# One more tap of the last image's last column fetched by ScalarE's single transfers

## The chip, the cores and the metric

The kernel runs on one core of a Trainium2 chip. The metric is device time of one execution in microseconds, the median of several runs; less is better.

## The reference, cut to what matters

Eight images of 32 x 32 pixels and 64 channels, float32. Two layers, each added to its input after a group normalisation: a diffusion layer (`_L0_conv_ref`, five steps with coefficients from depthwise convolutions and Sobel gradients) and a deformable 3 x 3 convolution (`_L1_conv_ref`). The second layer is where the change lies:

```python
wi = conv(x, w_offset) + b_offset            # 27 values for each pixel
o1, o2, m = split(wi, 3)                     # 9 offsets in y, 9 in x, 9 masks
py, px = o1 + base_y, o2 + base_x            # where each of 9 taps looks
y0, x0 = floor(py), floor(px); dy, dx = py - y0, px - x0
sampled = (v00*(1-dy)*(1-dx) + v01*(1-dy)*dx + v10*dy*(1-dx) + v11*dy*dx) * sigmoid(m)
out = einsum('bkcp,fck->bfp', sampled, filt) # 9 taps x 64 channels -> 64
```

Here v00 to v11 are the four neighbouring pixels of the place that a tap looks at, zero outside of the image.

## The kernel before

**Tiles.** One image is a unit `u` of 128 partitions: 4 sides of 8 columns (`WS` = 8), 32 rows each. A column (`col` = 8u + w, 0 to 63) is one pixel column of each side, so 128 pixels, one on each partition. Column 63 is the last image's last (`LAST`), and `w` = 7 (`FAR_W`) is the last of every image.

**Sampling.** After the first layer, SyncE writes the normalised image to a table in HBM (`write_table`); one entry of the table is 1 KB, the four corner pixels of a place. GpSimd then gathers: for each column one indirect DMA (L606) for each tap, which fetches 128 entries into one of five buffers `pixels`. Before a column's gathers it waits until the column five before has been multiplied (`s_weighted`). For the last column of each image one of nine taps, the ninth, isn't gathered: SyncE reads sixteen addresses at a time from `far_at` into registers (L524) and issues one transfer of 1 KB for each partition (L528) into `far_pixels`, 128 in all; `FAR_TAPS` says how many taps of each image go this way. For the next image it does the first 32 after its table, and the rest after the present image's first group of columns has been stored.

**A column's chain.** VectorE multiplies the entries by the corner weights (L984, `multiply`): the far taps first where there are any, then the gathered ones; the last column's in two parts (`LAST_TAPS`), with the addition of the three columns before it in between. TensorE turns the products with 16 matmuls (`flip0`), ScalarE copies them to SBUF (`copy0`, L1148, 128 x 512), TensorE turns the last pair of taps with 4 matmuls (`flip1`), ScalarE copies them (`copy1`, 128 x 128), and TensorE filters with 10 matmuls (`filt`, L1247). VectorE adds four filtered columns at a time to the image (`add`, L960), SyncE stores them. There is one PSUM bank for turned products and there are two buffers of products, so columns follow one another closely: a multiply waits for the turns of two columns before (`s_part`), `flip0` for the copies of the column before.

**Order.** Every engine's order is written out by hand in lists (`DVE_PIECES`, `ACT_PIECES`, `PE_PIECES`); each engine runs through its list, waiting for semaphores. The next image's first layer is woven between the columns of the present one. At the end, for columns 56 to 63, there is nothing more to weave in, and ScalarE's list is `copy0@56 copy1@56 copy0@57 copy1@57` and so on. In VectorE's list the addition of columns 56 to 59 (`add@14`) stands before the multiply of column 60.

The copies of ScalarE:

```python
def copy_part(col, r):
    if r == 0 and col >= 2:
        act.wait_ge(s_out, col - 1)
    act.wait_ge(s_part, col * len(PARTS) + r + 1)
    a, b = PARTS[r]
    act.activation(sampled_T[:, col % 2, a * P:b * P], turned[:, 0:(b - a) * P], ACT.Copy).then_inc(s_sT, 1)
```

Of the kernel before, what the change touches and what calls it, by code (L numbers as in the profile page):

```python
# [6 lines left out]
P = 128  # L7
UNITS = B
SIDES = P // H
WS = W // SIDES  # L10
# [11 lines left out]
ENTRY = 4 * C  # L22
ENTRIES = B * TY * TX
# [16 lines left out]
TABLE_DMAS = 2 * SIDES  # L40
# [13 lines left out]
LAST = B * WS - 1  # L54
SIDES_OF_C = P // C

LAST_TAPS = ((0, 6), (6, 8))

FAR_TAPS = (1, 1, 1, 1, 1, 1, 1, 1)
FAR_W, FAR_MOST = WS - 1, max(FAR_TAPS)  # L60
FAR_LOADED, FAR_FIRST = 16, 32

FIRST_COLS = 2

# [12 lines left out]
AT_LEFT, AT_ABOVE = (2 * C + WC, AT_Y + WC), (AT_Y + WC, 2 * C + WC)  # L77
AT_OWN = AT_Y + 2 * WC + H
PROD_ALL = AT_OWN + WC

# [52 lines left out]
copy0@43 haloc+6 copy1@43 main2+6 root1+7 main1+7 sig+6 cb0+7 gxs+7 copy0@44 gys+7 copy1@44 log+7 gate0+7 cb1+7  # L135
exp+7 copy0@45 dcopy+7 c0+7 copy1@45 gate1+7 pcopy+7 copy0@46 edgec+7 copy1@46 tR+7 copy0@47 tL+7 tU+7 tB+7 tO+7
tF+7 copy1@47 tC+7 copy0@48 copy1@48 copy0@49 relu+7 copy1@49 copy0@50 copy1@50 squares2+7 root2+7 copy0@51
haloc+7 copy1@51 main2+7 sig+7 copy0@52 copy1@52 copy0@53 copy1@53 copy0@54 copy1@54 copy0@55 copy1@55 copy0@56
copy1@56 copy0@57 copy1@57 copy0@58 copy1@58 copy0@59 copy1@59 copy0@60 copy1@60 copy0@61 copy1@61 copy0@62
copy1@62 copy0@63 copy1@63"""  # L140
PE_PIECES = """
sum1+0 sq1+0 biasm+0 turn+0 gx+0 gy+0 conv0a+0 conv0b+0 conv1a+0 conv0+0 conv1b+0 conv1+0 edge+0 fF+0 fL+0 own+0
stx0+0 fR+0 fC+0 fB+0 sty0+0 fU+0 sto0+0 fO+0 stf1+0 stx1+0 sty1+0 sto1+0 stf2+0 stx2+0 sty2+0 sto2+0 stf3+0
# [90 lines left out]
def build_program(nc, x_in, taps_in, offw_in, filt_in, offb_in, const_in, out_dram):  # L234
# [5 lines left out]
    with ExitStack() as ctx:  # L240
# [102 lines left out]
        s_table = sem("table_written")  # L343
# [122 lines left out]
        def write_side(engine, u, s):  # L466
# [6 lines left out]
            for k in range(2):  # L473
                engine.dma_start(table_y[u, LO - k:LO - k + H, at:at + count,
                                         k * 2 * C:(k + 1) * 2 * C], pairs).then_inc(s_table, 16)

        @block.sync
        def _(sp):
            def load_const(i):
# [33 lines left out]
                for side in range(SIDES) if u else TABLE_SP:  # L513
                    write_side(sp, u, side)

            def fetch_far(u, first, last):
                if first == 0:
                    sp.wait_ge(s_table, 16 * TABLE_DMAS * (u + 1))
                    sp.wait_ge(*emptied(u, "row"))
                    if u >= 2:  # L520
                        sp.wait_ge(s_weighted, (u - 1) * WS)
                for n in range(first, last, FAR_LOADED):
                    tap, p = divmod(n, P)
                    _, at = nc.values_load_multi_w_load_instructions(  # L524
                        far_at[tap:tap + 1, u % 2, p:p + FAR_LOADED], engines=(mybir.EngineType.SP,), min_val=0,
                        max_val=(ENTRIES - 1) * 4 * ENTRY, skip_runtime_bounds_check_because="positions are clipped")
                    for i in range(FAR_LOADED):
                        sp.dma_start(far_pixels[p + i:p + i + 1, u % 2, tap, :].bitcast(u8),  # L528
                                     table_bytes[bass.ds(at[i], 4 * ENTRY)]).then_inc(s_far[u], 16)

            write_table(0)
            fetch_far(0, 0, FAR_TAPS[0] * P)
            for u in range(UNITS):
                if u + 1 < UNITS:
                    write_table(u + 1)
                    fetch_far(u + 1, 0, FAR_FIRST)
                for g in range(GROUPS_U):
                    if g and u + 1 < UNITS:
                        fetch_far(u + 1, FAR_FIRST, FAR_TAPS[u + 1] * P)
                    sp.wait_ge(s_x2, u * GROUPS_U + g + 1)  # L540
                    done = (u, g) == (UNITS - 1, GROUPS_U - 1)
                    store_sides(sp, u, g * COLS, COLS - 1 if done else COLS, range(SIDES))
                    if g == 0 and RING <= u + RING - 1 < UNITS:

                        sp.wait_ge(s_store, 16 * SIDES * (u * GROUPS_U + 1))
                        for i in range(SIDES):
                            load_side(sp, u + RING - 1, i)
# [528 lines left out]
        def _(act):  # L1076
# [79 lines left out]
            for name, n in ACT_ORDER:  # L1156
# [52 lines left out]
                elif name in ("cb0", "cb1"):  # L1209
                    preset_gate(n, int(name[-1]))  # L1210
                elif name[0] == "t":
                    turned_coefficient(n, name[1])
                elif name == "relu":
                    normed_output(n)
                elif name == "haloc":
                    act.wait_ge(s_full, full(n, "halo"))
                    act.activation(xn2[:, WS + 1, :], bank(n, "halo")[:, 0:C], ACT.Copy).then_inc(s_act, 1)
                elif name == "sig":
                    act.wait_ge(s_pos, n + 2)
                    for what, a, b in (("off", 0, WS),) if n else (("offa", 0, FIRST_COLS), ("off", FIRST_COLS, WS)):  # L1220
                        z = bank(n, what)[:, a * OFFS:b * OFFS].rearrange("p (w o) -> p w o", o=OFFS)
                        act.activation(mask[:, a * K2:b * K2].rearrange("p (w k) -> p w k", k=K2), z[:, :, 2 * K2:OFFS],
                                       ACT.Sigmoid).then_inc(s_act, 1)
                    prepare()
                elif name == "sides":

                    act.wait_ge(*emptied(n, "halo"))
                    act.wait_ge(s_cleared, 16 * 3 * B)
                    for side in range(SIDES):
                        if side not in TABLE_SP:  # L1230
                            write_side(act, n, side)
                elif name in ("copy0", "copy1"):
                    copy_part(n, int(name[-1]))
            act.wait_ge(s_x2, UNITS * GROUPS_U + 1)
# [466 lines left out]
```

## Time and profile before

| what | value |
|---|---|
| median of 3 runs | 1265.11 us (1264.94 to 1278.21) |
| the profiled execution, its own time | 1272.82 us |
| its span, first to last instruction | 1270.7 us |
| mean granted clock of TensorE | 0.755 |
| GpSimd busy / TensorE busy / ScalarE busy | 548.2 / 788.3 / 240.5 us |
| gathers (L606) | 568, 947 ns each |
| far transfers (L528) | 1024 of 1 KB, on SyncE's queue |

Times in the rows are microseconds from the start of the span. The times of durations come from the profiled execution, which took 7.7 us longer than the median; the change is compared with the median. Issuing DMAs isn't counted as busy time of an engine; the timeline shows it as rows of the engine's queue (SPq, ACTq).

### The profile page before, as it was taken

How to read it: one execution, taken by the hardware profiler on the slowest of the kernel's cores; microseconds unless marked ns; L12 is line 12 of the kernel's file. 1: busy time of each engine (PE TensorE's matmuls, PEld its weight loads, DVE VectorE, ACT ScalarE, POOL GpSimd, SP SyncE). 2: the span in 40 equal slices, each digit the busy share in tenths (PEclk: the TensorE clock that was granted, in tenths of full speed). 3: DMA queues.
4: the chain of work that ended last, by engine and by line, in shares of the span. 5: the costliest groups of instructions: out<-in, count | busy, mean ns of one | idle time of the engine just before them, and what ended most of it. 6: DMA issues, size and time to landing. Idle time of an engine off the chain costs nothing.

```text
span 1270.7 us, 14534 instructions
## 1 busy us (share of the span) xinstructions
PE 788.3 (62%) x4714; PEld 692.0 (54%) x4714; DVE 534.8 (42%) x901; ACT 240.5 (19%) x471; POOL 548.2 (43%) x589
## 2 busy tenths in 40 slices
PE   8971576657663775847756558647558378460456
PEld 7760475456652674736655457536557267450345
DVE  5820464334740455424634348324365156340113
ACT  5220312221130310321112211303103121110001
POOL 2167033645326525354245452274352553457430
PEclk9975777867976777858868679677798588675568
DMA  4043012322123312332123321232122221233210
GB/s 129 14 115 107 3 52 72 103 73 76 56 72 96 89 41 75 81 90 71 47 68 106 88 76 43 68 108 80 53 72 68 83 81 44 71 105 104 71 56 13
DMA packets 55139, 92.75 MB, mean 73 GB/s; under 512 B 13384, under 2 KB 35480, under 8 KB 55064
## 3 DMA queue, kind: packets, MB, share of 16 engines
q0 software_dynamic: 27264, 74.49, 20.1%
q1 hardware_dynamic: 27064, 16.93, 5.1%
q8 instruction: 38, 0.62, 0.2%
q10 hardware_dynamic: 736, 0.41, 0.1%
q14 instruction: 37, 0.30, 0.1%
HBM read 79.37 MB, written 12.40 MB: 72 GB/s over the span
## 4 chain that ended last, share of the span: by engine, by line
another core or an unknown queue 43%; PE 28%; DVE 12%; issue 8%; ACT 8%; DMA 0%; DVEq 0%; SPq 0%; ACTq 0%
PE banks L1250 16%; PE banks L1247 12%; DVE weighted L984 3%; ACT sampled_T L1148 3%; ACT L1094 1%; DVE prod L855 1%; DVE prod L892 1%; DVE prod L874 1%; DVE prod L854 1%; DVE banks L835 1%; DVE prod L880 1%; ACT coef_T L1136 1%; DVE banks L836 1%; ACT gates L1116 0%
## 5 line engine op out<-in xcount | busy, mean ns | idle before, releaser
L606 POOL DMA_INDIRECT pixels<-table,index x568 | 537.8, 947 | 653.1 <-DVE weighted L984 308.9
L1250 PE MATMUL banks<-const,weighted 128*128 128x128 f32 x1280 | 232.4, 349 | 166.2 <-ACT sampled_T L1148 149.5
L1250 PEld LDWEIGHTS banks<-const,weighted 128*128 128x128 f32 x1280 | 209.0, 191 | 174.8 <-ACT sampled_T L1148 154.4
L1247 PE MATMUL banks<-conv_w,xT 128*128 128x64 f32 (+2 forms) x576 | 128.6, 355 | 163.2 <-issue 150.9
L984 DVE TENSOR_TENSOR weighted<-pixels,banks 128x2304 f32<-128x2304 f32 (+1 forms) x65 | 160.8, 2477 | 160.7 <-remote 91.0
L1247 PEld LDWEIGHTS banks<-conv_w,xT 128*128 128x128 f32 x576 | 106.2, 213 | 185.7 <-issue 166.6
L1148 ACT ACTIVATE sampled_T<-banks 128x512 f32<-128x512 f32 (+1 forms) x128 | 56.0, 437 | 655.6 <-remote 392.5
L1247 PE MATMUL banks<-filt,sampled_T 128*128 128x64 f32 x640 | 114.8, 345 | 66.3 <-ACT sampled_T L1148 59.1
L1247 PEld LDWEIGHTS banks<-filt,sampled_T 128*128 128x128 f32 x640 | 107.2, 256 | 76.6 <-ACT sampled_T L1148 65.8
L1250 PE MATMUL banks<-const,prod 128*128 128x128 f32 x816 | 119.7, 293 | 38.9 <-DVE prod L892 14.8
L1250 PEld LDWEIGHTS banks<-const,prod 128*128 128x128 f32 x816 | 99.0, 153 | 50.6 <-DVE prod L892 16.7
L1032 DVE SCALAR_TENSOR_TENSOR work<-banks,work 128x512 f32<-128x512 f32 x8 | 5.5, 691 | 142.2 <-issue 87.1
L1247 PE MATMUL banks<-xn,const 128*128 128x64 f32 (+2 forms) x238 | 59.2, 397 | 6.2 <-issue 4.3
L1136 ACT ACTIVATE coef_T<-banks 128x512 f32<-128x512 f32 x56 | 32.3, 596 | 99.2 <-PE banks L1250 58.3
L1247 PEld LDWEIGHTS banks<-xn,const 128*128 128x128 f32 x238 | 36.6, 202 | 23.4 <-issue 20.7
L1094 ACT ACT_TABLE_LOAD x33 | 42.3, 1283 | 2.3 <-PEq L1694 1.7
L1247 PEld LDWEIGHTS banks<-off_w,xT 128*128 128x128 f32 x300 | 37.0, 202 | 0.2 <-DVE xT L725 0.2
L1247 PE MATMUL banks<-off_w,xT 128*128 128x81 f32 (+3 forms) x300 | 36.6, 282 | 0.1
L650 DVE TENSOR_TENSOR xc<-x,banks 128x512 f32<-128x512 f32 x8 | 5.5, 686 | 71.7 <-remote 71.3
L1250 PE MATMUL banks<-const,coef 128*128 128x128 f32 x160 | 25.4, 293 | 14.9 <-ACT coef_T L1136 9.6
L1247 PE MATMUL banks<-gates,const 128*128 128x64 f32 (+3 forms) x120 | 32.3, 421 | 0.0
L854 DVE TENSOR_TENSOR prod<-coef_T,banks 128x512 f32<-128x512 f32 x16 | 11.0, 685 | 49.3 <-remote 23.2
(159 smaller groups left out, 743.7 us busy)
## 6 DMA issues: line engine op xcount, KB each, us to landing
far_pixels<-table SPq DMA_DIRECT2D x1024, 1.0 KB
pixels<-table,index POOLq DMA_INDIRECT x568
table<-xn SPq DMA_DIRECT2D x46, 128.0 KB, 3.0
table<-xn SPq DMA_DIRECT2D x16, 144.0 KB, 2.4
x<-x_in SPq DMA_DIRECT2D x30, 64.0 KB, 2.9
out_dram<-x SPq DMA_DIRECT2D x60, 32.0 KB
table<-corner_w SPq DMA_DIRECT2D x16, 70.0 KB
const<-const_in SPq DMA_DIRECT2D x2, 384.0 KB, 3.8
```

The costliest lines, as they stand in the source:

```text
L606: pool.indirect_dma_start(out=pixels[:, col % NB, k, :], out_offset=None, in_=table[0:(u + 1) * TY * TX, :], in_offset=bass.IndirectOffset ...
L835: seq(dve.tensor_tensor(target(m), (c0[:, :], c0_T)[1 - m % 2], target(m), ALU.mult))
L836: dve.tensor_tensor(target(m), (force[:, :], force_T)[1 - m % 2], target(m), ALU.add).then_inc(s_seeded, 1)
L854: dve.tensor_tensor(prod[:, left:left + WC], k[:, TO_LEFT * WC:(TO_LEFT + 1) * WC], h, ALU.mult).then_inc(s_prod, 1)
L855: ins = dve.tensor_tensor(prod[:, right:right + WC], k[:, TO_RIGHT * WC:(TO_RIGHT + 1) * WC], h, ALU.mult)
L874: dve.tensor_tensor(prod[:, at:at + WC], k[:, i * WC:(i + 1) * WC], h, ALU.mult).then_inc(s_prod, 1)
L984: return dve.tensor_tensor(weighted[:, col % 2, :, a:b, :].rearrange("p q k c -> p k q c"), entries.rearrange("p k (q c) -> p k q c", c=C) ...
L1094: act.activation(unused[:, i:i + 1], one, after)
L1136: act.activation(coef_T[:, TURNED_COEF[what], :], bank(u, "t" + what), ACT.Copy).then_inc(s_act, 1)
L1148: act.activation(sampled_T[:, col % 2, a * P:b * P], turned[:, 0:(b - a) * P], ACT.Copy).then_inc(s_sT, 1)
L1247: return pe.matmul(dst, lhsT, rhs, start=start, stop=stop, skip_group_check=True)
L1250: return pe.matmul(dst, data, moved, start=start, stop=stop, is_transpose=True, skip_group_check=True)
```

## The change

The last image's last column has two far taps instead of one: the ninth, which SyncE fetches as before, and the eighth, which was GpSimd's and which ScalarE now fetches, by 128 transfers of 1 KB in eight parts of sixteen (`far0` to `far7`, each with one load of sixteen addresses). A part stands in ScalarE's list behind each `copy1` of columns 54 to 61 and so ahead of the `copy0` of columns 55 to 62. GpSimd gathers seven taps of that column, not eight. The last multiply's second part has one tap instead of two, and the far multiply ahead of its first part has two instead of one. `far_at` and `far_pixels` get room for a second tap. SyncE's own code is only rewritten as shared functions.

```diff
-LAST_TAPS = ((0, 6), (6, 8))
-
-FAR_TAPS = (1, 1, 1, 1, 1, 1, 1, 1)
+LAST_TAPS = ((0, 6), (6, 7))
+
+
+FAR_TAPS = (1, 1, 1, 1, 1, 1, 1, 2)
 FAR_W, FAR_MOST = WS - 1, max(FAR_TAPS)
 FAR_LOADED, FAR_FIRST = 16, 32
+FAR_PARTS = P // FAR_LOADED
...
-haloc+7 copy1@51 main2+7 sig+7 copy0@52 copy1@52 copy0@53 copy1@53 copy0@54 copy1@54 copy0@55 copy1@55 copy0@56
-copy1@56 copy0@57 copy1@57 copy0@58 copy1@58 copy0@59 copy1@59 copy0@60 copy1@60 copy0@61 copy1@61 copy0@62
-copy1@62 copy0@63 copy1@63"""
+haloc+7 copy1@51 main2+7 sig+7 copy0@52 copy1@52 copy0@53 copy1@53 copy0@54 copy1@54 far0+7 copy0@55 copy1@55
+far1+7 copy0@56 copy1@56 far2+7 copy0@57 copy1@57 far3+7 copy0@58 copy1@58 far4+7 copy0@59 copy1@59 far5+7
+copy0@60 copy1@60 far6+7 copy0@61 copy1@61 far7+7 copy0@62 copy1@62 copy0@63 copy1@63"""
...
+        def far_ready(engine, u):
+            engine.wait_ge(s_table, 16 * TABLE_DMAS * (u + 1))
+            engine.wait_ge(*emptied(u, "row"))
+            if u >= 2:
+
+                engine.wait_ge(s_weighted, (u - 1) * WS)
+
+        def fetch_far(engine, engine_type, u, tap, first, last):
+            for p in range(first, last, FAR_LOADED):
+                _, at = nc.values_load_multi_w_load_instructions(
+                    far_at[tap:tap + 1, u % 2, p:p + FAR_LOADED], engines=(engine_type,), min_val=0,
+                    max_val=(ENTRIES - 1) * 4 * ENTRY, skip_runtime_bounds_check_because="positions are clipped")
+                for i in range(FAR_LOADED):
+                    engine.dma_start(far_pixels[p + i:p + i + 1, u % 2, tap, :].bitcast(u8),
+                                     table_bytes[bass.ds(at[i], 4 * ENTRY)]).then_inc(s_far[u], 16)
...
+                elif name[:3] == "far":
+                    far_ready(act, n)
+                    part = int(name[3:]) * FAR_LOADED
+                    fetch_far(act, mybir.EngineType.Activation, n, 0, part, part + FAR_LOADED)
```

## Rows read from the trace of the kernel before

**Rows 1.** The page: the engines' busy time, and the chain that ended last.
```profile
PE 788.3 (62%) x4714; PEld 692.0 (54%) x4714; DVE 534.8 (42%) x901; ACT 240.5 (19%) x471; POOL 548.2 (43%) x589
...
another core or an unknown queue 43%; PE 28%; DVE 12%; issue 8%; ACT 8%; DMA 0%; DVEq 0%; SPq 0%; ACTq 0%
```

**Rows 2.** Timeline of ScalarE: start, duration, what [idle before, releaser].
```profile
1186.29 0.28 ACT L1148 ACTIVATE sampled_T<-banks 128x128 f32<-128x128 f32 x1 [1.20 <-PE banks L1250]
1192.52 0.60 ACT L1148 ACTIVATE sampled_T<-banks 128x512 f32<-128x512 f32 x1 [5.96 <-PE banks L1250]
...
1214.75 0.60 ACT L1148 ACTIVATE sampled_T<-banks 128x512 f32<-128x512 f32 x1 [20.15 <-remote]
...
1222.16 0.60 ACT L1148 ACTIVATE sampled_T<-banks 128x512 f32<-128x512 f32 x1 [5.33 <-issue]
...
1230.99 0.60 ACT L1148 ACTIVATE sampled_T<-banks 128x512 f32<-128x512 f32 x1 [7.21 <-remote]
...
1238.77 0.60 ACT L1148 ACTIVATE sampled_T<-banks 128x512 f32<-128x512 f32 x1 [5.70 <-PE banks L1250]
...
1248.81 0.60 ACT L1148 ACTIVATE sampled_T<-banks 128x512 f32<-128x512 f32 x1 [8.41 <-PE banks L1250]
...
1255.22 0.60 ACT L1148 ACTIVATE sampled_T<-banks 128x512 f32<-128x512 f32 x1 [4.79 <-PE banks L1250]
...
1260.08 0.60 ACT L1148 ACTIVATE sampled_T<-banks 128x512 f32<-128x512 f32 x1 [3.23 <-PE banks L1250]
```

**Rows 3.** Timeline of GpSimd: the ends of its last two runs of gathers.
```profile
1210.84 0.94 POOL L606 DMA_INDIRECT pixels<-table,index  x1 [0.30 <-issue]
1219.38 0.94 POOL L606 DMA_INDIRECT pixels<-table,index  x1 [7.59 <-DVE weighted L984]
...
1228.12 0.95 POOL L606 DMA_INDIRECT pixels<-table,index  x1 [0.30 <-issue]
```

**Rows 4.** SyncE's queue: six stretches' groups of sixteen far transfers; one address load.
```profile
1185.49 5.59 SPq L528 DMA_DIRECT2D far_pixels<-table  x16
...
1192.44 11.61 SPq L528 DMA_DIRECT2D far_pixels<-table  x16
...
1206.15 11.34 SPq L528 DMA_DIRECT2D far_pixels<-table  x16
...
1218.85 6.22 SPq L528 DMA_DIRECT2D far_pixels<-table  x16
...
1226.46 7.61 SPq L528 DMA_DIRECT2D far_pixels<-table  x16
...
1235.44 5.10 SPq L528 DMA_DIRECT2D far_pixels<-table  x16
...
L524 SPq TENSOR_LOAD <-far_at x1: 1228/1228/1228, 1234.1 to 1234.1; - x1
```

**Rows 5.** ScalarE at 893.9: a waiting copy; the semaphore wait behind it (L1131).
```profile
893.88 0.28 ACT L1148 ACTIVATE sampled_T<-banks 128x128 f32<-128x128 f32 x1 [9.96 <-remote]
...
L1131 ACTq EVENT_SEMAPHORE  x1: 17/17/17, 893.9 to 893.9; - x1
```

**Rows 6.** Timeline of VectorE: the last column's multiply, far tap and first part.
```profile
1256.57 0.42 DVE L984 TENSOR_TENSOR weighted<-far_pixels,banks 128x256 f32<-128x256 f32 x1 [3.86 <-PE banks L1250]
1256.91 1.75 DVE L984 TENSOR_TENSOR weighted<-pixels,banks 128x1536 f32<-128x1536 f32 x1
```

**Rows 7.** Timeline of TensorE: sixteen turns of column 56 and of column 63.
```profile
1196.84 3.62 PE L1250 MATMUL banks<-const,weighted 128*128 128x128 f32 x16
...
1262.91 1.93 PE L1250 MATMUL banks<-const,weighted 128*128 128x128 f32 x16
```

**Rows 8.** Stretches: us, busy time (x instructions) by engine, PEclk, DMA share, GB/s.
```profile
1186.00:1200.00 14.00, 12.52 (x57) 11.47 (x56) 4.85 (x3) 1.15 (x3) 8.40 (x9) 0.50 0.26 76
...
1256.00:1270.70 14.70, 9.35 (x74) 7.99 (x74) 3.26 (x5) 2.02 (x5) 0.00 (x0) 0.94 0.04 10
```

**Rows 9.** Line L457, the loads of x: issue to landing.
```profile
DMA to landing us min/median/max: 1.9/2.6/4.5
```

More of the change, by code:

```diff
@@ L514, in write_table, with fetch @@
                     write_side(sp, u, side)
-            def fetch_far(u, first, last):
+            write_table(0)
+            def fetch(u, first, last):
                 if first == 0:
[L518 to L532, printed above, removed]
+                    far_ready(sp, u)
+                fetch_far(sp, mybir.EngineType.SP, u, FAR_TAPS[u] - 1, first, last)
+            fetch(0, 0, P)
             for u in range(UNITS):
@@ L535, in _ @@
                     write_table(u + 1)
-                    fetch_far(u + 1, 0, FAR_FIRST)
+                    fetch(u + 1, 0, FAR_FIRST)
                 for g in range(GROUPS_U):
                     if g and u + 1 < UNITS:
-                        fetch_far(u + 1, FAR_FIRST, FAR_TAPS[u + 1] * P)
+                        fetch(u + 1, FAR_FIRST, P)
                     sp.wait_ge(s_x2, u * GROUPS_U + g + 1)
```

## The prediction

> **What bounds the kernel now.** I read three views in this order: the page's shares, the chain that ended last, and then the timeline of one engine at a time from 1184 us, where ScalarE issues the first of the new transfers. Everything earlier is the same instruction for instruction, but for two matrix rows instead of one in the far addresses.
>
> The page says that no engine is full: GpSimd with its gathers is busy 43% of the span, and the largest share of the last chain, 43%, is put down to "another core or an unknown queue" [rows 1]. The timeline of ScalarE shows what that is: copies of turned pixels whose idle time is marked "remote", the longest in this stretch being 20.15 us before 1214.75 and 7.21 us before 1230.99 [rows 2]. Set beside GpSimd's queue, both end shortly after a run of gathers does: the gather that starts at 1210.84 lasts 0.94, and the copy starts 3.0 us after its end; the last gather of all starts at 1228.12, ends at 1229.07, and the next copy starts 1.9 us later [rows 2, 3]. So while GpSimd gathers, TensorE's "turned" signal can come late. That is the one way in which the gather that goes could matter.
>
> From 1231 on GpSimd is silent, and the time to the end is a serial chain: copy0 (0.60), a short turn, copy1 (0.28), ten filter matmuls, sixteen turns, copy0 of the next column. The reader is to see in [rows 2] that ScalarE's idle time before each copy0 is then put down to TensorE and is 3 to 9 us. Those idle gaps are the room that the change fills.
>
> **What is removed.** One gather of 568, on GpSimd: 1.25 us from one start to the next (eight starts from 1219.38 to 1228.12) [rows 3]. Its data are wanted by the last column's multiply at 1256.57, 27 us after GpSimd's end [rows 3, 6]: nothing there waits for it. What it can give is the release of the copy at 1230.99 by 1.25 us, and only if that copy is still waiting for this release; below it waits for something later, so I take 0 and keep 1.25 us as the bound. The second part of the last multiply has one tap instead of two; it runs beside the last sixteen turns and is booked at nothing: if that cover fails it is worth a quarter of a microsecond as a gain.
>
> **What is added on ScalarE's queue.** Eight parts, each one load of sixteen addresses and sixteen pairs of a register move and a transfer. The trace has no such part on ScalarE; the nearest rows are SyncE's own groups of sixteen, the same code. SyncE's last one ran when GpSimd was silent: 5.10 us for the sixteen and 1.23 us for the load [rows 4], 6.4 us with the small steps between. The five groups before it take, from one start to the next, 6.95, 13.71, 12.70, 7.61 and 8.98 us with their loads [rows 4]: slower while GpSimd gathers. I take, for each part, SyncE's group at the same time of the trace, and 6.4 us after 1235.
>
> The first part also waits three times: for the image's table, for the far addresses and for a multiply of the image before. GpSimd gathers image 7 from that table and SyncE transfers with those addresses before 1186 [rows 4], so all three are met and cost nothing; unmet, they would hold up every copy behind them. The 128 KB themselves are as much as one gather moves.
>
> Where does a part start? It stands behind copy1 in ScalarE's order, and copy1 waits for TensorE. At 893.9 us a copy1 starts after 9.96 us of waiting, and the semaphore instruction behind it, whose own condition (products of the image before) had long been met, starts at that same moment, not earlier [rows 5]. So the queue stands behind a waiting copy, and a part has from copy1's start to the next copy0's start. That gap is the idle time before copy0 plus copy1's 0.28 us [rows 2]. The page "Trace Analysis" of the Trainium skill (section "Sequencer Loop") has the sequencer push an engine instruction into a queue, where it then waits, which would let a part begin earlier, under the waiting copy; the row at 893.9 speaks against it here, and by it the sum would be that of the first rival below.
>
> Gap against part, in order (us):
> far0: gap 6.24, part 6.95, late by 0.7.
> far1: gap 20.43, part 13.71, hidden under the wait for the end of the gathers.
> far2: gap 5.61, part 7.61, late by 2.0.
> far3: gap 7.49, part 8.98, late by 1.5. Now copy0 waits for this part and not for the gathers' end, which is why the missing gather gives nothing.
> far4: gap 5.98, part 6.4, late by 0.4.
> far5: gap 8.69, part 6.4, hidden: VectorE's addition and next multiply lie in this gap.
> far6: gap 5.07, part 6.4, late by 1.3.
> far7: gap 3.51, part 6.4, late by 2.9.
> The delays add up, since each copy0 starts the next column's chain: 8.8 us.
>
> **A new wait at the end.** The last column's multiply now also waits for far7's transfers. Before, it started at 1256.57, as soon as column 61 was turned, and ended 2.3 us later, well ahead of the sixteen turns at 1262.91 which need it [rows 6, 7]. Now the last transfer is issued just before copy0 of column 62. No row has the landing of a 1 KB transfer; the shortest load shown takes 1.9 us, the median 2.6 [rows 9]. I take 1.9, since 1 KB is less than any of those. Then two far taps (0.6) and six gathered taps (1.75): 4.25 us after copy0 of column 62, where the turns began 2.83 us after it (1260.08 to 1262.91). Late by another 1.4 us; between 0 and 2.1 us by other landings. Queued behind this wait on VectorE are the last additions; TensorE waits for the multiply.
>
> SyncE's own fetch has room: its 96 transfers end at 1240.5, and their data were wanted at 1256.57 [rows 4, 6].
>
> **The sum.** 8.8 + 1.4 = 10.2 us later, in a span of 1270.7 us whose execution took 1272.8. The median of the runs shown is 1265.1, 7.7 us below that execution, so I add the difference to the median: 1275.3 us.
>
> With every part at the quiet 6.4 us, far0 is late by 0.2, far2 by 0.8 and far3 by nothing, and the sum is 7.0 us: 1272.1. That is the low end of the forecast's own band. TensorE can add to it: in the last stretch its granted clock is 0.94, and the sixteen turns take 1.93 us; at 1196.84, in a stretch with 0.50, which is 1.2 GHz instead of 2.4, the same turns took 3.62 [rows 7, 8]. Should the longer pauses bring the lower clock to the last column, the turns cost 1.7 us more, and the filters and short turns around them, by estimate, as much again or a little more: up to 4 us, and the high end is 1280.
>
> **The rivals.**
> First, on the other side: issuing is hidden. If a part costs ScalarE at most the smallest gap, 3.5 us (0.2 us for a transfer and nothing for the load), or starts early enough, no copy is late, and the missing gather lets the copy at 1230.99 go 1.25 us earlier: 1263.9. If the queue runs ahead of the waiting copy, parts get the time from copy0 to copy0, longer by up to 1.8 us (0.60 of copy0 and the 1.20 of idle at 1186.29): far7 stays late by 1.1, far2 by 0.2, the landing by 1.4, and 1268 comes out. Against it stand SyncE's 6.4 us [rows 4] and the row at 893.9 [rows 5]; for it, that ScalarE has never issued this form in this trace. The page "DMA: Bandwidth & Descriptors" (section "Issuing engines are not separate DMA queues") holds that issuing from several engines saves only the sequencer's time to initiate, usually small beside the transfer; by that rule the parts would cost nothing and the end would be this rival's.
>
> Second: two queues in the gathers. SyncE slows from 5.1 to 11.6 us for sixteen when GpSimd gathers [rows 4]. If ScalarE and SyncE issuing together put far2 and far3 at the slow groups' 13.71 and 12.70, these are late by 8.1 and 5.2 instead of 2.0 and 1.5: 9.8 us more, 1285. It decides as soon as a part takes over 9 us while GpSimd is active. Against it: at those times the gathers begin or end, and a part can catch up when they pause.
>
> Third: the parts change which signals of TensorE come late. far0 moves the next column's work by 0.7 us against the run of gathers, and a signal just inside or outside of the run is worth up to the 20 us gap [rows 2]; either sign, some microseconds.
>
> **How the numbers follow.** Forecast (1272 to 1280) 0.56; first rival (1263 to 1269) 0.22; second, with the third where it costs (1281 to 1292), 0.19; the third as a large gain 0.03. The range that holds 8 in 10 takes in the first rival down to 1264 and the second to its priced 1285: 1264 to 1286. One per cent, 12.65 us, is about what a measurement of this kernel can tell from no change. Slower by more than that, over 1277.8: the second rival and a third of the forecast's band, 0.36. Faster by that: 0.02. Within it: 0.62.
>
> **What would show it.** In the changed trace: a row of sixteen transfers on ScalarE's queue between copies, 5.1 us long after 1235 and 6 to 12 before; copy0 of columns 57 to 62 later than in [rows 2], the delay growing to about 9 us at column 62; GpSimd's last run one gather shorter with nothing moving earlier; VectorE's far multiply with 128x512 starting some 2 us after copy0 of column 62 instead of after copy1 of column 61. I am wrong if a ScalarE group takes under 4 us, if it begins before copy1, or if the copies at the column where gathers end come earlier.

## The result, and the profile after

The changed kernel took 1286.36 us (median of ten runs, 1277.15 to 1291.45), the kernel before 1268.62 us beside it (ten runs, 1259.24 to 1278.21): a ratio of 1.0141, 95% interval 1.0103 to 1.0180, some 18 us slower. Forecast were 1275.3 us and a range up to 1286.0. The forecast added its 10.2 us to the 1265.1 us of the first three runs of the kernel before; its ten runs have a median 3.5 us higher.

The profiled execution of the changed kernel has a span of 1285.4 us at a mean granted clock of 0.752. Its page has the same picture as [rows 1], with one new entry in the chain, ScalarE's queue (ACTq) with 4%:

```profile
PE 789.6 (61%) x4714; PEld 694.4 (54%) x4714; DVE 534.4 (42%) x901; ACT 240.1 (19%) x471; POOL 548.7 (43%) x588
...
another core or an unknown queue 43%; PE 28%; DVE 10%; issue 8%; ACT 7%; ACTq 4%; DMA 0%; DVEq 0%; SPq 0%
```

The next view is the timeline of ScalarE, which answers to [rows 2]. The changed part starts with copy1 of column 54 (0.28 us at 1183.80); each ACTq line is the sixteen transfers of one part, and the 0.60 line after it is the copy0 that had to wait.

```profile
1183.80 0.28 ACT L1157 ACTIVATE sampled_T<-banks 128x128 f32<-128x128 f32 x1 [1.21 <-PE banks L1263]
1185.18 5.46 ACTq L493 DMA_DIRECT2D far_pixels<-table  x16
1190.74 0.60 ACT L1157 ACTIVATE sampled_T<-banks 128x512 f32<-128x512 f32 x1 [6.67 <-issue]
...
1193.45 8.66 ACTq L493 DMA_DIRECT2D far_pixels<-table  x16
1202.22 0.60 ACT L1157 ACTIVATE sampled_T<-banks 128x512 f32<-128x512 f32 x1 [9.85 <-issue]
...
1205.38 13.08 ACTq L493 DMA_DIRECT2D far_pixels<-table  x16
1225.57 0.60 ACT L1157 ACTIVATE sampled_T<-banks 128x512 f32<-128x512 f32 x1 [21.27 <-remote]
1227.37 0.28 ACT L1157 ACTIVATE sampled_T<-banks 128x128 f32<-128x128 f32 x1 [1.21 <-PE banks L1263]
1228.73 5.39 ACTq L493 DMA_DIRECT2D far_pixels<-table  x16
1234.22 0.60 ACT L1157 ACTIVATE sampled_T<-banks 128x512 f32<-128x512 f32 x1 [6.57 <-PE banks L1263]
...
1262.09 0.60 ACT L1157 ACTIVATE sampled_T<-banks 128x512 f32<-128x512 f32 x1 [6.51 <-PE banks L1263]
1263.89 0.28 ACT L1157 ACTIVATE sampled_T<-banks 128x128 f32<-128x128 f32 x1 [1.20 <-PE banks L1263]
1265.25 5.34 ACTq L493 DMA_DIRECT2D far_pixels<-table  x16
1270.69 0.60 ACT L1157 ACTIVATE sampled_T<-banks 128x512 f32<-128x512 f32 x1 [6.53 <-issue]
1272.03 0.28 ACT L1157 ACTIVATE sampled_T<-banks 128x128 f32<-128x128 f32 x1 [0.75 <-PE banks L1263]
1278.16 0.60 ACT L1157 ACTIVATE sampled_T<-banks 128x512 f32<-128x512 f32 x1 [5.85 <-PE banks L1263]
```

Three readings. First, a part's first transfer begins 1.36 us after the start of copy1 (1227.37 to 1228.73; 1.35 to 1.38 in all eight parts), so the queue does not run ahead of a waiting copy. Where GpSimd is silent the sixteen take some 5.4 us and the next copy0 starts 6.8 us after copy1 (1263.89 to 1270.69); beside the gathers two groups took 8.66 and 13.08 us. Second, the releaser of a copy0 that waited for a part reads "issue" or even "PE", not its own queue; what shows the wait is that the sixteen transfers end 0.1 us before copy0 (1265.25 and 5.34 make 1270.59). Third, the long "remote" wait has moved: 20.15 us ahead of copy0 of column 56 in [rows 2], 21.27 us ahead of copy0 of column 57 here, while column 56 comes 10 us earlier, counted from copy1 of column 54.

From the start of copy1 of column 54 to the last instruction it is 84.4 us before (1186.29 to 1270.7) and 101.6 us after (1183.80 to 1285.4): 17.2 us more, as much as the runs show. Up to copy0 of column 58, the first after GpSimd's last gather in the kernel before (in the changed one copy0 of column 57 is), the loss is 5.7 us (44.7 against 50.4); behind it, with GpSimd silent in both, 11.5 us (39.7 against 51.2).

**Up to column 58**, GpSimd's timeline, which answers to [rows 3], shows what became of the runs of gathers:

```profile
1196.68 0.95 POOL L615 DMA_INDIRECT pixels<-table,index  x1 [0.30 <-issue]
1202.83 0.95 POOL L615 DMA_INDIRECT pixels<-table,index  x1 [5.20 <-DVE weighted L993]
...
1221.59 0.94 POOL L615 DMA_INDIRECT pixels<-table,index  x1 [0.30 <-issue]
```

Before, the eighteen gathers of columns 61 and 62 ran as one but for 0.8 us, from 1189.16 to 1211.78, held up the turned signal of column 56, and then paused 7.6 us ahead of column 63. Now GpSimd pauses for 5.2 us after column 61, the signal passes in that pause, and the gathers of columns 62 and 63 run on as one, for 19.7 us. TensorE's turns of column 57 are done by 1210.2 (sixteen, 3.62 us from 1206.60, in TensorE's timeline below), yet copy0 starts at 1225.57, 3.0 us after the end of the last gather. That is the same delay behind a run as in [rows 2, 3].

**Behind column 58**, the stretches by TensorE's clock (from copy0 of column 58 to the end; columns as in [rows 8]), first before, then after:

```profile
1231.00:1270.70 39.70, 26.95 (x164) 23.64 (x164) 11.47 (x10) 5.24 (x12) 0.00 (x0) 0.76 0.04 11
```
```profile
1234.20:1285.40 51.20, 36.27 (x164) 32.12 (x164) 11.48 (x10) 5.25 (x12) 0.00 (x0) 0.57 0.04 10
```

The same 164 matmul instructions take 26.95 us at a granted 0.76 and 36.27 us at 0.57, which is nearly all at the lower level of 1.2 GHz. TensorE's timeline of the changed kernel shows it in the last column, whose turns took 1.93 us in [rows 7]:

```profile
1206.60 3.62 PE L1263 MATMUL banks<-const,weighted 128*128 128x128 f32 x16
...
1271.34 0.66 PE L1263 MATMUL banks<-const,weighted 128*128 128x128 f32 x4 [1.70 <-ACT sampled_T L1157]
1272.36 2.29 PE L1260 MATMUL banks<-filt,sampled_T 128*128 128x64 f32 x10 [0.37 <-ACT sampled_T L1157]
1274.44 3.62 PE L1263 MATMUL banks<-const,weighted 128*128 128x128 f32 x16
```

What the engine did before: from column 59 on it stood idle 1.24 to 1.70 us ahead of the short turn wherever a part held copy0, where in the kernel before it was 0.75 us. The sixteen turns of every column there took 3.24 us or more; in the kernel before those of the last two columns took 1.92 and 1.93 us.

The 11.5 us divide, column by column. The parts: the gaps from copy1 to copy0 were 5.98, 8.69, 5.07 and 3.51 us before, and a part needs 6.85, so far4, far6 and far7 cost 0.9, 1.8 and 3.3 us (5.9 with the rounding of the rows), and far5 nothing. The clock: 0.45 us in each of two columns (copy0 to copy1 takes 1.80 us in place of 1.35), 0.5 us in the filter ahead of column 60, 2.6 us between copy0 of 62 and of 63 (7.47 against 4.87) and 1.5 us behind it (7.24 against 5.75): some 5.6 us. This is a reading of one execution's rows; the idle matmuls below test it.

VectorE's last multiply, the place of the landing wait, answers to [rows 6]:

```profile
1271.66 0.69 DVE L993 TENSOR_TENSOR weighted<-far_pixels,banks 128x512 f32<-128x512 f32 x1 [13.81 <-DMA far_pixels<-table]
1272.27 1.75 DVE L993 TENSOR_TENSOR weighted<-pixels,banks 128x1536 f32<-128x1536 f32 x1
```

It waits for the transfers and starts 0.97 us after copy0 of column 62, not 1.9. It is done at 1274.02, before the slow filter (1272.36, 2.29 us) lets the turns begin: nothing is late by it here.

### The profile page after: what moved, and what is told of

It is laid out like the page before. It is cut to its first block, busy times and chain, and to the rows that moved or that the text cites. A ratio compares the mean times of both kernels' runs of the same rounds, so it can differ in the third digit from the quotient of the medians.

```text
span 1285.4 us, 14807 instructions
## 1 busy us (share of the span) xinstructions
PE 789.6 (61%) x4714; PEld 694.4 (54%) x4714; DVE 534.4 (42%) x901; ACT 240.1 (19%) x471; POOL 548.7 (43%) x588
## 4 chain that ended last, share of the span: by engine, by line
another core or an unknown queue 43%; PE 28%; DVE 10%; issue 8%; ACT 7%; ACTq 4%; DMA 0%; DVEq 0%; SPq 0%
PE banks L1263 16%; PE banks L1260 11%; ACTq L493 3%; ACT sampled_T L1157 3%; DVE weighted L993 2%; ACT L1103 1%; DVE prod L901 1%; DVE prod L864 1%; DVE prod L883 1%; DVE prod L863 1%; ACTq L489 1%; ACT coef_T L1145 1%; DVE banks L844 1%; DVE banks L845 0%
## 5 line engine op out<-in xcount | busy, mean ns | idle before, releaser
L1263 PE MATMUL banks<-const,weighted 128*128 128x128 f32 x1280 | 239.9, 357 | 180.5 <-ACT sampled_T L1157 163.8
L1263 PEld LDWEIGHTS banks<-const,weighted 128*128 128x128 f32 x1280 | 216.2, 196 | 189.4 <-ACT sampled_T L1157 169.2
L1260 PE MATMUL banks<-filt,sampled_T 128*128 128x64 f32 x640 | 121.6, 360 | 64.5 <-ACT sampled_T L1157 61.3
L1260 PEld LDWEIGHTS banks<-filt,sampled_T 128*128 128x128 f32 x640 | 113.5, 270 | 75.4 <-ACT sampled_T L1157 68.9
L1263 PE MATMUL banks<-const,prod 128*128 128x128 f32 x816 | 116.8, 288 | 45.6 <-DVE prod L901 22.1
L1263 PEld LDWEIGHTS banks<-const,prod 128*128 128x128 f32 x816 | 95.6, 149 | 57.3 <-DVE prod L901 23.7
L1260 PE MATMUL banks<-xn,const 128*128 128x64 f32 (+2 forms) x238 | 56.1, 382 | 4.8 <-issue 4.6
```

What stands on the lines that cost most here:

```text
L1260: return pe.matmul(dst, lhsT, rhs, start=start, stop=stop, skip_group_check=True)
L1263: return pe.matmul(dst, data, moved, start=start, stop=stop, is_transpose=True, skip_group_check=True)
```

## The experiments

For every kernel two numbers are taken from its profile beside the measured ratio, both as above: from copy1 of column 54 to copy0 of column 58, and from there to the last instruction. Ratios are to the kernel before on the same chip; one per cent is 12.7 us.

| kernel | parts on ScalarE | to column 58 | to the end | ratio (95% interval) |
|---|---|---|---|---|
| before | none | 44.7 | 39.7 | 1 |
| after | far0 to far7 | 50.4 | 51.2 | 1.0141 (1.0103 to 1.0180) |
| after, run again | far0 to far7 | 50.8 | 49.3 | 1.0099 (1.0068 to 1.0130) |
| no parts | none | 43.6 | 39.5 | 0.9961 (0.9939 to 0.9984) |
| first four | far0 to far3 | 50.9 | 36.8 | 1.0017 (0.9987 to 1.0047) |
| last four | far4 to far7 | 43.5 | 49.8 | 1.0032 (1.0010 to 1.0054) |
| gathers held | far0 to far7 | 44.2 | 50.2 | 1.0055 (1.0030 to 1.0080) |
| idle matmuls | far0 to far7 | 50.8 | 47.4 | 1.0080 (1.0051 to 1.0109) |
| copies in place of parts | none | 42.8 | 48.1 | 1.0066 (1.0043 to 1.0090) |

**No parts.** All eight parts are left out, and VectorE waits for SyncE's transfers alone; what is left of the change is the gather that goes.

```
-... far0+7 copy0@55 copy1@55 far1+7 copy0@56 ... far7+7 copy0@62 ...
+... copy0@55 copy1@55 copy0@56 ... copy0@62 ...
-    dve.wait_ge(s_far[u], 16 * P * FAR_TAPS[u])
+    dve.wait_ge(s_far[u], 16 * (P * FAR_TAPS[u] - (LEFT_OUT if u == UNITS - 1 else 0)))
```

> The changed kernel with all eight of ScalarE's parts left out, so the eighth tap of the last column is not fetched and an old value is weighed in its place; the missing gather, the two-tap multiply and the larger tiles stay. If ScalarE's parts are the whole cost: -1 to +2 us against the kernel before. Rival, that the last columns' order or the other pieces cost (two far taps, the gather's absence, the moved tiles): +5 us or more remain.

Column 58 comes 1.1 us earlier than before and the end 1.3 us earlier: the copy that waits for the end of the gathers does gain the missing one, when no part stands in its place. So the loss lies in the parts, all of it. The measured gain of 0.4% (5 us) is outside of the -1 to +2 us that were expected, and more than the 1.3 us that this stretch shows; where the rest lies was not found.

**First four and last four.** The same edit, with far4 to far7 left out in the one and far0 to far3 in the other.

> The changed kernel with parts far0 to far3 alone, issued while GpSimd still gathers; the other 64 transfers are left out and old values weighed in their place. If the loss is 5.7 us up to the first copy of column 58 (late signal, far0 to far3) and 11.5 us behind it (far4 to far7 and the clock): +4 to +7 us. Rival, that a part costs the same wherever it stands: half of the loss, +8 to +9.

> The changed kernel with parts far4 to far7 alone, issued when GpSimd is silent; the other 64 transfers are left out and old values weighed. By the split above: the stretch behind the first copy of column 58 is 10 to 12 us longer than before, less the 1.1 us that the missing gather gives: +9 to +11. Rival, equal parts: +8 to +9 with both halves alike; rival, that late signals are the loss: +0 to +4.

In the profiles the two halves of the loss come apart. With far0 to far3 the way to column 58 is 50.9 us and the way from there no longer than before (36.8 us, at a granted clock of 0.86); with far4 to far7 it is the other way about. The measured times are smaller than expected: +2.2 us (-1.7 to +6.0) for the first four in place of +4 to +7, and +4.1 us (1.3 to 6.9) for the last four in place of +9 to +11, next to the +0 to +4 of a rival, although their stretches show +8.9; the profiled execution of that kernel was the slowest of its thirteen. Measured from the kernel without parts, the first four cost 0.56% and the last four 0.71%, some 7 and 9 us; together that is 1.27%, where the eight cost 1.38% in the repeat. That agrees, but it counts the 5 us of the kernel without parts, most of them unexplained and measured on another chip. So where the halves cost is shown by the rows, and how much only roughly.

**After, run again**, on the chip of these two, to set them beside it.

> The changed kernel once more, beside the other kernels of this call. Every theory expects what it measured first: about +17 us against the kernel before (1.0141); below +10 would mean that the first figure was partly a matter of the chip.

The ratio is lower than at first, 1.0099, with overlapping intervals; the two halves repeat within 2 us. In this execution the clock rose for the last column's short turn, and copy0 of 63 to the end took 5.8 us. Behind column 58 the gaps with a part again cost 5.9 us, and the rest of the loss, put down to the clock, is 3.7 us.

**Gathers held.** GpSimd is made to wait, ahead of the last column's gathers, for copy0 of column 57, so that the run of sixteen is broken; the parts stay.

```
+                    if col == LAST:
+                        pool.wait_ge(s_sT, (col - 6) * len(PARTS) + 1)
```

> The changed kernel with one more wait on GpSimd: the gathers of column 63 start only when ScalarE has made the first copy of column 57. If the late signal counts (in the changed kernel the gathers of columns 62 and 63 run on without a pause and TensorE's turned signal of column 57 arrives 15 us late, after them): that copy comes some 10 us earlier and the end 6 to 10 us earlier than in the changed kernel, +7 to +12 against the kernel before. Rival, that ScalarE's queue alone sets the pace: within 2 us of the changed kernel, +15 to +20.

In its timeline of ScalarE, copy0 of column 57 and of 58:

```profile
1224.39 0.60 ACT L1159 ACTIVATE sampled_T<-banks 128x512 f32<-128x512 f32 x1 [11.81 <-remote]
...
1235.93 0.60 ACT L1159 ACTIVATE sampled_T<-banks 128x512 f32<-128x512 f32 x1 [9.46 <-remote]
```

The wait ahead of column 57 falls from 21.27 to 11.81 us, and column 58 is back at 44.2 us, where it was before the change, with all of far0 to far3 in place. So the 5.7 us are the run of gathers that had joined, and not the issue time of the first four parts. Behind column 58 nothing changes (50.2). The measured +7.0 us (3.8 to 10.2) is at the lower end of the +7 to +12 expected.

**Idle matmuls.** Four matmuls into an unused bank ahead of the short turn of the last six columns, to keep TensorE's clock up.

```
+                if r and col >= WARM_FROM:
+                    for i in range(WARM_TAIL):
+                        mm(banks[:, 5, 0:P], ones[:, :], ones[:, :], True, True)
```

> The changed kernel with four idle matmuls on TensorE ahead of the short turn of columns 58 to 63, where it waits for ScalarE, so that its pauses shrink from 1.4 us to about 0.5. If the pauses made by the parts bring the lower clock: the granted clock of the last 40 us rises from about 0.55 towards 0.9 and the end comes 4 to 7 us earlier than in the changed kernel. Rival, the clock does not follow these pauses: granted clock stays below 0.65 and the end is 0 to 3 us later.

The stretch behind column 58, and TensorE's timeline in the last column:

```profile
1245.30:1292.70 47.40, 30.57 (x209) 27.91 (x207) 11.39 (x10) 5.24 (x12) 0.00 (x0) 0.86 0.04 11
```
```profile
1283.03 1.33 PE L1261 MATMUL banks<-filt,sampled_T 128*128 128x64 f32 x10 [0.37 <-ACT sampled_T L1158]
1284.87 1.97 PE L1264 MATMUL banks<-const,weighted 128*128 128x128 f32 x16 [0.51 <-DVE weighted L994]
```

The granted clock is 0.86 in place of 0.57, the last turns take 1.97 us in place of 3.62, and the end comes 1.9 to 3.8 us earlier than in the two executions of the changed kernel; copy0 of 62 to copy0 of 63 takes 5.58 us, and from there to the end 5.77, which gives back 3.4 of the 4.1 us there. Now the late multiply does show: the turns wait 0.51 us for it. So a lower clock is part of the loss: 2 to 4 us came back in this execution, where 4 to 7 were expected, and the matmuls added take time of their own. The medians alone do not settle it, as 1.0080 lies within the interval of the repeat (1.0068 to 1.0130).

That the pauses bring the lower clock is not shown by this run: TensorE still stands idle 3.17 us ahead of the short turn of column 59 and 3.08 us ahead of that of column 61. What does go with the clock is whether the copies are held. Behind column 58 the granted clock is 0.57, 0.67, 0.64, 0.64 and 0.65 in the five executions without idle matmuls where parts or copies stand between copy1 and copy0 (after, its repeat, last four, gathers held, copies in place of parts), and 0.76, 0.80 and 0.86 in the three without (before, no parts, first four).

**Copies in place of parts.** The kernel before, in which ScalarE copies one row of gates onto another ten times at each place of a part: it is held as long, and moves nothing.

```
+                elif name == "hold":
+                    for i in range(HOLD):
+                        seq(act.activation(gates[:, 0, :], gates[:, 1, :], ACT.Copy))
```

> The kernel before, with ten chained copies of 128x512 on ScalarE, about 6.7 us of work that nobody needs, where the changed kernel has a part; no new transfer, all gathers as before. If what costs is that ScalarE's queue is held between copies: +13 to +20 us against the kernel before, as the changed kernel. Rival, that the second queue's transfers cost (contention with SyncE and the gathers): +3 to +8.

ScalarE's timeline at column 61:

```profile
1260.34 0.28 ACT L1149 ACTIVATE sampled_T<-banks 128x128 f32<-128x128 f32 x1 [0.75 <-PE banks L1254]
1260.51 6.58 ACT L1235 ACTIVATE gates<-gates 128x512 f32<-128x512 f32 x10
1267.12 0.60 ACT L1149 ACTIVATE sampled_T<-banks 128x512 f32<-128x512 f32 x1
```

Held for 6.8 us from copy1 to copy0, with no transfer and no landing, it loses 8.4 us behind column 58 (48.1 against 39.7), where the parts lose 9.6 to 11.5. So most of the loss there is the time in which ScalarE can't take the next copy; the 1.2 to 3.1 us between them may be transfers, landing or the spread. Up to column 58 it has other pauses of GpSimd and is 1.9 us early. The whole costs +8.5 us (5.5 to 11.5), between the +13 to +20 expected and the rival's +3 to +8: as a whole this run decides for neither, and its stretch behind column 58 does.

**Does a part cost anything where it fits?** In all kernels so far, late signals of TensorE move the columns by more than that. So GpSimd was made to pause. First by letting it go only a few columns ahead: it waits for copy0 of the column three (or four) back.

```
+                    if col >= LEAD:
+                        pool.wait_ge(s_sT, (col - LEAD) * len(PARTS) + 1)
```

> The kernel before, with one more wait on GpSimd in all images: a column's gathers start only when the first copy of the column three before is made, so that long runs of gathers are broken up. If TensorE's late signals come from long runs of gathers (three to five waits of 15 to 47 us in each image): the 46.8 us wait ahead of column 54 falls below 10 us and the end comes 30 us or more earlier. Rival, that the gathers are what all wait for in the end: within 10 us, or later by up to 50 us where columns now wait for gathers that start late.

> The changed kernel with the wait of c_lead3 (a column's gathers start when the first copy of the column three before is made). There GpSimd paces the last columns, ScalarE's gaps are 9 to 17 us up to column 60 and 5.2, 5.0 and 3.5 behind, and GpSimd's last gather ends 2 us before the first copy of column 62. If a part costs what it exceeds its gap: far6 and far7 late by some 1.6 each, the missing gather gives up to 1.25, the clock some 2: +1 to +5 us against c_lead3's ratio of 0.9215, so 0.922 to 0.926. Rival, that ScalarE's parts cost the same in every surrounding: +12 and more, 0.931.

> The kernel before with the wait of c_lead3 on the column four before instead of three, so runs of gathers are up to 11 us longer. If signals get late the longer a run lasts: slower than c_lead3, ratio 0.93 to 0.97. Rival, that c_lead3 starves VectorE by starting gathers late: faster than c_lead3, below 0.92.

Measured: 1179.3 us (0.9215, 0.9177 to 0.9254) for the kernel before with three columns, 1155.4 us (0.9118, 0.9079 to 0.9157) for the changed one, 1170.6 us (0.9207, 0.9155 to 0.9260) with four. Eight per cent lay in the order of the gathers, but half of ScalarE's idle time ahead of the copies is still put down to "remote" (249.4 of 502.8 us with three columns), so these say nothing on the parts. Their expectations were missed: with three columns the wait ahead of column 54 fell from 46.8 to 14.7 us and not below 10, though the end came far earlier; the changed kernel came out faster than the 0.922 to 0.926 forecast, on another chip than the one it was to be set beside; four columns fell between both of their ranges. Then pauses within a column: GpSimd waits, after its fourth and eighth gather (or the eighth alone), until their pixels have landed.

```
+                        if k in (3, 7) and arrived(col, k) is s_pixels[col % NB]:
+                            pool.wait_ge(s_pixels[col % NB], 16 * (sum(map(gathered, range(col % NB, col, NB))) + k + 1))
```

> The kernel before, with GpSimd waiting after the eighth gather of each column until that column's gathers have landed, some 2 us, before it goes on; no tie to any copy. If what delays TensorE's signal is the backlog of gathers under way, which such a pause drains: the waits of 15 to 47 us shrink and the ratio falls to 0.93 or less. Rival, that only holding the gathers to the pace of the copies helps: 0.98 to 1.02.

> The same with a second pause in each column, after the fourth gather. Signals were seen late from 7 to 8 us after the start of a run on; runs of 5 us should let nearly all through: ratio below that of c_land1, 0.91 or less, unless the pauses themselves (64 columns by some 4 us) become the bound: then 0.95 to 1.0. Rival as for c_land1.

> The kernel before with GpSimd pausing after the fourth and eighth gather of each column until their pixels have landed, a second time, as the yardstick for the next run: 1034 us, ratio 0.815 to the kernel before, spread within 6 us.

> The kernel after with the same pauses of GpSimd. By the theory that a part costs what does not fit between copy1 and the next copy0 (6.8 us against a gap), the change is hidden here: these gaps are 12 to 14 us and the last one 8.7, and the gather that goes takes 1.25 us from GpSimd, which paces the last columns: 1 to 3 us under the run above, ratio 0.812 to 0.814. By the rival theory that the parts cost their issue wherever they stand, or slow the gathers beside them, it comes out 6 to 12 us above the run above, 0.820 to 0.825.

> The kernel before with four pauses in each column, after the second, fourth, sixth and eighth gather, in place of two. If the late signals of TensorE are gone already with two pauses, the two more cost 2 us each in the columns that GpSimd paces, and it is slower than the run with two: 1060 to 1130 us. If a run of four gathers still holds some signals back, it is faster: 1000 to 1030 us.

| pauses in a column | kernel | median, us | ratio (95% interval) |
|---|---|---|---|
| one | before | 1133.3 | 0.8913 (0.8861 to 0.8965) |
| two | before | 1034.1 | 0.8153 (0.8114 to 0.8192) |
| two, again | before | 1031.7 | 0.8128 (0.8079 to 0.8177) |
| two | after | 1031.0 | 0.8121 (0.8070 to 0.8172) |
| four | before | 1272.5 | 1.0034 (1.0008 to 1.0060) |

With two pauses the changed kernel is as fast as the one before, on the same chip (1031.0 and 1031.7 us; the 0.7 us between them is inside the spread). ScalarE's timeline in the changed kernel with two pauses, around far7:

```profile
999.24 0.28 ACT L1159 ACTIVATE sampled_T<-banks 128x128 f32<-128x128 f32 x1 [1.20 <-PE banks L1265]
1000.60 5.34 ACTq L493 DMA_DIRECT2D far_pixels<-table  x16
1012.22 0.60 ACT L1159 ACTIVATE sampled_T<-banks 128x512 f32<-128x512 f32 x1 [12.70 <-PE banks L1265]
```

The part is as long as ever (1.36 and 5.34 us), but the gap is 13 us, because GpSimd now paces the columns, and the copy has 6.3 us in hand. So a part that fits costs little. From copy1 of column 54 to the end it is 135.1 us here, against 133.9 and 134.7 in the two executions without the change, with one gather of 1.25 us fewer; the 6 to 12 us of the rival are out, a cost of about 2 us is not. What a column costs GpSimd also explains the run with four pauses, which was forecast at 1060 to 1130 us: nine gathers and four pauses of some 2 us make 18 us a column (copy0 to copy0 there), nine and two 15 us. In its profile none of the copies' idle time is put down to "remote" any more.

## Why the prediction was wrong, by its steps

**What held.** The queue stands behind a waiting copy; a part runs from copy1 to the next copy0; what does not fit delays the column, and with GpSimd silent the delays add up. The first rival is out by the rows: in all eight parts the first transfer begins 1.35 to 1.38 us after copy1 starts, and the sixteen cost 5.3 us or more. The page "Perfetto Trace Analysis" of the Trainium skill (section "Sequencer Loop") has the sequencer push an engine instruction into a queue, where it waits. That a part begins under such a waiting copy, as the prediction drew from it, these rows do not show. By the page "DMA: Bandwidth & Descriptors" of the Trainium skill (section "Issuing engines are not separate DMA queues") the time to initiate is usually small beside the transfer. In this trace it is what costs: far7's sixteen take 5.34 us to issue, 0.33 each, and the last has landed at most 1.07 us after its issue ends (1270.59 to the multiply at 1271.66).

**The step that failed: TensorE's clock was left out of the sum.** The prediction saw it, as "up to 4 us" at the high end of the forecast's band, and booked the last column at the 1.93 us of [rows 7], the turns at the higher clock. In the changed kernel the turns of the last column ran at the lower level, 3.62 us: by the rows the clock cost some 5.6 us in place of 0, and 3.7 in the repeat; the idle matmuls gave 2 to 4 back. It is the largest part of the 7 us between the forecast of +10.2 and the +17.2 of the profile. The measured 1286.4 us is 11.1 above the forecast; the other 4 us are the base, 3.5 us higher than the one added to, and the difference between the profiles' +17.2 and the medians' +17.7.

**Also missed: the signal at the gathers' end.** The delay of 0.7 us for far0 was right (copy0 of column 55 6.95 us after copy1 in place of 6.23), and its consequence was the third rival. For far1 to far3 the forecast took the wait of 20 us as fixed at column 56. It moved to column 57: +5.7 us at column 58, where the sum had 4.2, by another cause. Breaking the run took it away. The sum was also wrong in itself there: it kept far0's 0.7 us, which a fixed wait ahead of column 56 would have swallowed, so that by its own account it should have had 3.5 us at column 58 and 9.5 in all. That far0's 0.7 us moved the wait is read from the order of the rows; with GpSimd's waits unchanged, the long wait stands ahead of column 57 in all four profiles with far0 to far3 and ahead of column 56 in the three without them, but no run has far0 by itself.

**The size of a part.** 6.85 us in place of 6.4, since load and first transfer take 1.36 us and the sixteen 5.4: 5.9 us for far4 to far7 in place of 4.6. That far5 is hidden was right.

**The landing.** 0 in place of 1.4: the multiply started 0.97 us after copy0 in place of 1.9, and the slow filter covered it; at the higher clock it cost 0.5.

**What is removed.** Booked at 0, and 0 it was in the changed kernel, as the copy there waits for a part; 1.1 us when no part stands there. Two readings of the prediction were off and changed nothing: the eighth tap was wanted by the last multiply's second part at 1263.46, not at 1256.57, and the multiply that started at 1256.57 ended 2.1 us later, not 2.3.

Together: 1.5 (signal, 5.7 less 4.2), 1.3 (part), 5.6 (clock), less 1.4 (landing) make the 7.0 us that were missing. Second rival, slower parts beside the gathers: far2's sixteen did take 13.08 us, but under the late signal, and far3 ran after the gathers, in 5.39. Of the slow groups only far1's, 8.66 us, held a copy, that of column 56, and with the gathers held such parts left column 58 at 44.2 us; so it was not where the loss lay. The range ended next to this rival's 1285; the clock and a moved signal together were priced in no case, and they were what came.

Left open: the runs without parts are 5 us faster than before, of which 1.3 us were found. The two measurements of the whole change, 1.0141 and 1.0099, put it at 17.9 and 12.7 us, each with some 4 to 5 us to either side. Why the granted clock is lower where the copies are held was not isolated.

## What to carry to other kernels

Work put on a queue between two steps of a serial chain is to be costed gap by gap, from the start of the instruction ahead of it, with its first latency included; and when the sum lengthens another engine's idle time, the durations of that engine are to be taken from rows at the lower clock, not from the stretch as it was. Where a wait is put down to an unknown releaser, find its cause first: here it was worth 18% of the time, against 1% for the change, and one such wait went from one column to the next with parts of a few microseconds ahead of it.

## What was not expected of the hardware

Beside a run of indirect gathers on GpSimd, one each 1.25 us without a pause, signals of TensorE come late, some by a few microseconds and some only when the run has ended. The longest case before, GpSimd's first and last gather of a run of 45 and ScalarE's two copies around it:

```profile
1121.16 0.94 POOL L606 DMA_INDIRECT pixels<-table,index  x1 [21.79 <-issue]
...
1176.17 0.94 POOL L606 DMA_INDIRECT pixels<-table,index  x1 [0.30 <-issue]
```
```profile
1137.42 0.28 ACT L1148 ACTIVATE sampled_T<-banks 128x128 f32<-128x128 f32 x1 [5.66 <-issue]
1184.48 0.60 ACT L1148 ACTIVATE sampled_T<-banks 128x512 f32<-128x512 f32 x1 [46.79 <-remote]
```

TensorE's sixteen turns for that copy end at 1143.2; it starts 41 us later, 7.4 us after the end of the run's last gather. The copy at 1137.42 was late too, in the middle of the run: its four turns were done by 1132.5 (TensorE's timeline). VectorE's multiply waits for the same turns and starts at the same moment, which speaks for a late signal and against a delay in ScalarE's own queue:

```profile
1131.81 0.66 PE L1250 MATMUL banks<-const,weighted 128*128 128x128 f32 x4 [3.15 <-ACT sampled_T L1148]
```
```profile
1137.42 0.42 DVE L984 TENSOR_TENSOR weighted<-far_pixels,banks 128x256 f32<-128x256 f32 x1 [9.73 <-issue]
```

With a pause for landing after each four or five gathers (GpSimd's timeline with two pauses; 2.08 us of idle time)

```profile
704.32 0.95 POOL L606 DMA_INDIRECT pixels<-table,index  x1 [0.30 <-issue]
707.34 0.95 POOL L606 DMA_INDIRECT pixels<-table,index  x1 [2.08 <-DMA pixels<-table,index]
```

the copies' idle time put down to "remote" falls from 392.5 to 55.7 us (groups of ScalarE by line, before and with two pauses):

```profile
L1148 ACT ACTIVATE sampled_T<-banks 128x512 f32<-128x512 f32 (+1 forms) x128 | 56.0, 437 | 655.6 <-remote 392.5 <-PE banks L1250 226.4 <-issue 36.7
```
```profile
L1150 ACT ACTIVATE sampled_T<-banks 128x512 f32<-128x512 f32 (+1 forms) x128 | 55.8, 436 | 416.5 <-PE banks L1252 310.7 <-remote 55.7 <-issue 50.0
```

and the kernel takes 1034 us in place of 1269, a ratio of 0.8153 (0.8114 to 0.8192). It beats both kernels, with the change or without it. How a run of gathers delays the signals was not shown, only that they come late beside it and that pauses for landing nearly end this.
